# Fetching x on two queues, with fewer warm-up products, eps on VectorE, earlier casts of V and later embedding steps

## The chip, the cores and the metric

The kernel runs on all eight cores of one Trainium2 chip. Every core works on four of the 32 sequences and has its own copies of all weights to load; no core waits for another. The metric is the device time in microseconds of the slowest core. Two runs of the kernel before took 175.65 and 177.06 us, median 176.35.

## The reference

Two layers follow each other on x [32, 128, 512], in fp32, each with a condition vector `emb` [32, 1024] (`cond_2048`), 16 heads of 32:

```python
# layer 0: linear attention
xn = layernorm(x) * norm_scale + norm_bias
q, k, v = xn @ Wq + bq, xn @ Wk + bk, xn @ Wv + bv
k = where(mask, -inf, k); v = where(mask, 0, v)
q = softmax(q, axis=head_dim); k = softmax(k, axis=tokens)
y = q @ (k^T @ v)                                   # per head
scale, shift = split(silu(emb) @ film_emb_W + film_emb_b)
h = layernorm(y) * film_norm * (1 + scale) + shift
x = x + silu(h) @ film_out_W + film_out_b
# layer 1: the same frame, with y = softmax(q k^T + mask) @ v
```

## The kernel before

A core's four sequences are two pairs. A unit u is one pair in one layer: u = 0, 1 are the pairs in layer 0, u = 2, 3 in layer 1. Tokens lie on the 128 partitions for normalization and by-row products; a normalized sequence is turned (transposed by TensorE) to have features on partitions for products with weights. Each fp32 operand of a weight product is split into a rounded upper part and a remainder (`w_hi`, `w_lo`, `xT_hi`, `xT_lo`), and a product is made of three: hi*hi, lo*hi, hi*lo. ScalarE casts the upper parts (`upper`, L528); VectorE forms the remainders of K's and Q's weights of layer 0 (`lower_weight`, L1362), GpSimd those of V, of the output weights and others (L445).

The program has no scheduler: each of the five engines has its instructions in an order written by hand, and semaphores hold them together. Where an engine's instruction waits, all that is written behind it on that engine waits too.

*Loads.* The weights are 32 pieces of 512 KB, sent by SyncE (`load`, L341) through a ring of five `raw` slots; piece i waits until piece i - 5 has been used. Pieces 0 to 5 are the halves of K, Q and V (KW, QW, VW) of layer 0, 6 to 13 the embedding matrix of layer 0, 14 and 15 its output weights (OW), the rest layer 1. SyncE's queue begins with the two halves (sequences) of the first pair of x (L372, L373, the second counted by `x_second_in`), then pieces 0 and 1, the bias rows, pieces 2 to 4, the second pair of x, piece 5 and on. ScalarE's queue begins with three small loads: `cols` (46 KB, columns of biases, scales and the condition), `mask_cols` (2 KB) and `mask_row` (2 KB), L677 to L679.

*The start.* VectorE takes the statistics of the first pair as each half lands (`x_stats`, L1320 to L1325, one call for each sequence s), GpSimd makes 1/sqrt(var + eps) of them in two instructions (`root`: an addition of eps, L405, a power, L407, and for later units a shift, L410), VectorE normalizes (`x_norm`, L1329). Between its normalizations of the first and the second half VectorE has `valid`, an operation on `mask_cols` for which it waits for `mask_cols_in`. TensorE begins with `keep_warm(18)`: 18 products of the identity with itself into an unused bank (L809), turns the first pair (`turn_x`, L819), makes one product that counts the valid tokens (L1204), runs `keep_warm(10)`, and starts K with `k0_first` (L901): a first round of 16 products hi*hi, for which the cast of the second half of K's weights is awaited, then lo*hi, then hi*lo.

*Layer 0 on TensorE from there* (names of calls; second argument s, the sequence of the pair): `q0` (L838 to L865), `embed(0, 0)`, `v_rows(0, 0)`, `embed(0, 2)`, `v_rows(0, 1)`, `turn_x(1, ·)`, `turn_k(0)` (L972), `embed(0, 4)`, `turn_q(0)` (L983), `v_times_k` (L992), `embed(0, 6)`, `k0(1, 0)` (L880), `turn_embedding(0)` (L1093), `q_times_attn` (L1007), `k0(1, 1)`, ... An `embed(0, k)` (L1085) multiplies two embedding pieces with the condition into `bank_t`; after the last ScalarE copies the bank to `xt` (`copy_embedding`, L595), and `turn_embedding` turns it. `turn_q(0)` needs `q_exp` of VectorE and ScalarE and stands behind VectorE's reading of V in time (`v_read_out`, L1413).

*ScalarE's order between the casts of Q and V:* the tanh of the condition, four instructions that clear parts of `q_wide` (`clear_wide`, L675), then the two casts of V (L528), then the load of `wide_rows` (L660).

Of the kernel before, what the change touches and what calls it, by code (L numbers as in the profile page):

```python
# [22 lines left out]
ALU = mybir.AluOpType  # L23
# [4 lines left out]
P = 128  # L28
# [3 lines left out]
HC = H // C  # L32
# [7 lines left out]
EPS = 1e-5  # L40
# [3 lines left out]
KW, QW, VW, OW = range(4)  # L44
# [23 lines left out]

WARM_START, WARM_TURNED = 18, 10

# [9 lines left out]
def need(eng, sem, count):  # L80

    if count > 0:
        eng.wait_ge(sem, count)
# [14 lines left out]
def build():  # L98
# [14 lines left out]
    with ExitStack() as ctx:  # L113
        def sb(name, shape, dt=F32, c=ctx):
            return c.enter_context(nc.sbuf_tensor(name, shape, dt))
# [33 lines left out]
        eps = sb("eps", [P, 2])  # L149
        power = sb("power", [P, 2])  # L150
        stats = sb("stats", [P, 2, 6])
        moments = sb("moments", [P, 2, 2])
        rstd = sb("rstd", [P, 2])
        y_sum = sb("y_sum", [P, 2, H])
        y_stats = sb("y_stats", [P, 2, 2, 6])
# [181 lines left out]
        def _(sp):  # L337
# [34 lines left out]
            sp.dma_start(res[:, 0, 0], x_dram[0][:, 0]).then_inc(x_in[0], 16)  # L372
            sp.dma_start(res[:, 0, 1], x_dram[0][:, 1]).then_inc(x_second_in, 16)  # L373
            load(0)
# [25 lines left out]
        def _(pool):  # L400
            def root(u, s):

                need(pool, x_normed, 2 * (u - 1) + s + 1)
                pool.wait_ge(moments_done, 2 * u + s + 1)
                nc.gpsimd.tensor_tensor(out=rstd[:, s:s + 1], in0=moments[:, s, 1:2], in1=eps[:, 0:1], op=ALU.add).then_inc(eps_added, 1)  # L405
                pool.wait_ge(eps_added, 2 * u + s + 1)
                nc.gpsimd.tensor_tensor(out=rstd[:, s:s + 1], in0=rstd[:, s:s + 1], in1=power[:, 0:1], op=ALU.pow).then_inc(rstd_done, 1)  # L407
                if u > 0:
                    pool.wait_ge(rstd_done, 2 * u + s + 1)
                    nc.gpsimd.tensor_scalar(x_shift[:, s:s + 1], moments[:, s, 0:1], rstd[:, s:s + 1], -1.0,  # L410
                                            ALU.mult, ALU.mult).then_inc(x_shift_done, 1)
# [108 lines left out]
        def _(act):  # L520
# [151 lines left out]
            def clear_wide(part):  # L672

                act.wait_ge(zero_set, 1)
                nc.scalar.activation(part.rearrange("p c s t -> p (c s t)"), zero[:].broadcast_to([P, 2 * C * T]), ACT.Copy).then_inc(wide_cleared, 1)  # L675

            act.dma_start(cols[:], cols_dram).then_inc(cols_in, 16)  # L677
            act.dma_start(mask_cols[:], mask_cols_dram).then_inc(mask_cols_in, 16)
# [16 lines left out]
            nc.scalar.activation(cond_t[:], cols[:, COND:NCOLS], ACT.Tanh, scale=0.5).then_inc(cond_tanh_done, 1)  # L695
            for h in range(HC // 2, HC):
                clear_wide(q_wide[:, h, 0])
                clear_wide(q_wide[:, h, 1])
            upper(0, VW, 0)
            upper(0, VW, 1)  # L700
            wide_load(0)
            k_expose(0, 0)
# [10 lines left out]
            k_read(0, 1)  # L713
            q_read(0)
            copy_embedding(0)
            upper(0, OW, 0)
            upper(0, OW, 1)
# [87 lines left out]
        def _(pe):  # L805
# [404 lines left out]
            v_rows(0, 0)  # L1210
            embed(0, 2)
            v_rows(0, 1)
            turn_x(1, 0)
            turn_x(1, 1)
            turn_k(0)
            embed(0, 4)
            turn_q(0)
            v_times_k(0, 0)
            v_times_k(0, 1)
            embed(0, 6)  # L1220

            k0(1, 0)
            turn_embedding(0)
            q_times_attn(0, 0)
# [87 lines left out]
        def _(dve):  # L1312
            link = chained(dve, chain)

            def x_stats(u, s):
# [8 lines left out]
                nc.vector.memset(idle[:], 0.0)  # L1324
                nc.vector.bn_aggr(moments[:, s, :], stats[:, s, :]).then_inc(moments_done, 1)  # L1325

            def x_norm(u, s):
# [463 lines left out]
```

## Time and profile before

| | us |
|---|---|
| runs | 175.65, 177.06 (median 176.35) |
| profiled execution | 176.42 |
| span of its slowest core (6) | 174.6 |
| spans of cores 0 to 7 | 172.6, 171.7, 173.7, 173.5, 174.4, 172.8, 174.6, 171.2 |
| busy on core 6: PE | 164.8 (94%) |
| VectorE | 123.2 (71%) |
| ScalarE | 87.5 (50%) |
| GpSimd | 61.2 (35%) |

The profile shows one execution, on its slowest core, and the trace holds all eight. PE is TensorE, PEld its weight loads, DVE VectorE, ACT ScalarE, POOL GpSimd, SP SyncE; SPq and ACTq are the DMA queues that SyncE and ScalarE fill. Lines are those of the kernel before. The matmuls are pipelined, so a group's busy time overlaps that of the next by a little; starts are the safer numbers. A product of plain fp32 operands (warm-up, turning, embedding) is two instructions. A span begins with the first instruction of a core and ends with its last.

### The profile page before, as it was taken

The page shows a single profiled execution, that of the slowest core. Times are in us where ns is not written, and L with a number is a line of the kernel's source. Part 1 is how long each engine was busy: PE and PEld are TensorE (multiplying, and loading weights), DVE is VectorE, ACT ScalarE, POOL GpSimd, SP SyncE. Part 2 cuts the span into 40 slices and gives each one's busy share as a digit, 9 for nine tenths or more (in the row PEclk, how much of TensorE's full clock was granted, in tenths as well). Part 3 has the DMA queues.
Part 4 walks back from the last instruction along what each step waited for, and adds up shares of the span by engine and source line. Part 5 has one row for each costly group of instructions (what it writes and reads, how often), then busy time and mean ns, then how long its engine had stood idle before and what let it go on. Part 6 is the DMA issues. An engine that isn't in the chain of part 4 may idle for free.

```text
span 174.6 us, 4190 instructions; the slowest of 8 cores (171.2 to 174.6 us)
## 1 busy us (share of the span) xinstructions
PE 164.8 (94%) x1364; PEld 133.9 (77%) x1364; DVE 123.2 (71%) x279; ACT 87.5 (50%) x140; POOL 61.2 (35%) x99
## 2 busy tenths in 40 slices
PE   5779999999999999599999999999999999999993
PEld 5669986677988878499598567677999777678783
DVE  5479999996588988798597397801372688707793
ACT  4849935565865373961353031864426103862450
POOL 6120097780399626080632220214212920201100
PEclk9987999999999999999999999999999999999999
DMA  4698895988633420616796930000005460000006
GB/s 118 153 312 261 276 348 138 288 293 212 276 120 122 135 109 0 162 78 227 257 276 244 214 116 0 4 0 4 0 4 120 88 154 0 4 2 4 2 0 240
DMA packets 7135, 23.40 MB, mean 134 GB/s; under 512 B 1221, under 2 KB 1477, under 8 KB 6858
## 3 DMA queue, kind: packets, MB, share of 16 engines
q1 hardware_dynamic: 6536, 22.04, 41.8%
q10 hardware_dynamic: 578, 1.10, 2.1%
q8 instruction: 11, 0.18, 0.4%
q14 instruction: 10, 0.08, 0.2%
HBM read 18.94 MB, written 1.05 MB: 114 GB/s over the span
## 4 chain that ended last, share of the span: by engine, by line
PE 68%; DVE 15%; issue 7%; DMA 3%; ACT 2%; POOL 2%; DVEq 1%; ACTq 0%; SPq 0%; POOLq 0%
PE bank_a L880 7%; PE bank_b L880 5%; PE bank_b L1153 4%; PE bank_a L1153 4%; PE bank_t L1085 3%; DMA res<-x 3%; PE bank_a L838 3%; PE bank_a L809 2%; PE bank_y L1048 2%; PE bank_b L838 2%; PE bank_t L838 2%; DVE yz L1500 2%; DVE yz L1477 2%; PE bank_a L901 2%; PE bank_t L901 2%
## 5 line engine op out<-in xcount | busy, mean ns | idle before, releaser
L445 POOL TENSOR_TENSOR w_lo<-raw,w_hi 128x512 fp32r<-128x512 f32 x18 | 24.2, 1372 | 35.4 <-ACT w_hi L528 22.1
L528 ACT CAST w_hi<-raw 128x1024 fp32r<-128x1024 f32 x15 | 15.3, 1047 | 3.2 <-DMA raw<-stream 1.8
L880 PE MATMUL bank_a<-xT_hi,w_hi 128*128 128x256 f32 x48 | 12.5, 293 | 1.2 <-ACT xT_hi L556 1.2
L880 PE MATMUL bank_a<-xT_hi,w_lo 128*128 128x256 f32 x48 | 12.0, 282 | 0.0
L647 ACT ACTIVATE prob<-bank_a,score_off 128x512 f32<-128x512 f32 x8 | 5.4, 686 | 13.0 <-PE bank_a L1157 13.0
L809 PE MATMUL bank_a<-ident 128*128 128x128 f32 x56 | 9.8, 353 | 1.9 <-POOL ident L461 1.9
L451 POOL TENSOR_TENSOR v<-v,cols_sb 128x512 f32<-128x512 f32 x4 | 4.2, 1040 | 19.9 <-DVE v L1416 19.9
L416 POOL TENSOR_TENSOR y_rstd<-y_moments,eps 128x1 f32<-128x1 f32 x8 | 1.5, 191 | 27.2 <-DVE y_moments L1486 27.2
L880 PEld LDWEIGHTS bank_a<-xT_hi,w_hi 128*128 128x128 f32 x48 | 9.1, 191 | 2.3 <-issue 2.3
L809 PEld LDWEIGHTS bank_a<-ident 128*128 128x128 f32 x56 | 9.4, 266 | 1.9 <-issue 1.9
L1500 DVE TENSOR_SCALAR yz<-bank_y,film 128x128 f32<-128x128 f32 x26 | 8.7, 403 | 2.7 <-PE bank_y L1015 2.3
L1473 DVE RECIPROCAL y_sum<-bank_y 128x16 f32<-128x16 f32 (+1 forms) x5 | 1.2, 232 | 13.3 <-PE bank_y L1194 13.3
L431 POOL TENSOR_TENSOR res<-res,wide_rows 128x512 f32<-128x512 f32 x8 | 10.5, 1342 | 0.0
L1362 DVE TENSOR_TENSOR w_lo<-raw,w_hi 128x1024 fp32r<-128x1024 f32 x7 | 9.6, 1405 | 0.0
L880 PEld LDWEIGHTS bank_a<-xT_hi,w_lo 128*128 128x128 f32 x48 | 9.1, 191 | 0.0
L1085 PE MATMUL bank_t<-raw,cond_pad 128*32 128x512 f32 x64 | 8.3, 602 | 0.0
L838 PE MATMUL bank_a<-w_hi,xT_hi 128*128 128x512 f32 x20 | 8.1, 406 | 0.0
L880 PE MATMUL bank_b<-xT_hi,w_hi 128*128 128x256 f32 x32 | 8.1, 285 | 0.0
L880 PE MATMUL bank_b<-xT_hi,w_lo 128*128 128x256 f32 x32 | 8.0, 283 | 0.0
L549 ACT ACTIVATE yz<-yz,y_shift,y_rstd 128x512 f32<-128x512 f32 x6 | 4.9, 813 | 6.0 <-POOL y_shift L423 6.0
L675 ACT ACTIVATE q_wide<-zero 128x1024 fp32r<-128x1024 f32 x8 | 7.9, 1048 | 0.0
L880 PE MATMUL bank_a<-xT_lo,w_hi 128*128 128x256 f32 x48 | 7.8, 284 | 0.1
(272 smaller groups left out, 481.1 us busy)
## 6 DMA issues: line engine op xcount, KB each, us to landing
raw<-stream SPq DMA_DIRECT2D x32, 512.0 KB, 6.0
q_wide<-qT SPq DMA_DIRECT2D x8, 256.0 KB, 4.4
wide_rows<-wide ACTq DMA_DIRECT2D x2, 512.0 KB, 4.6
k_wide<-kT SPq DMA_DIRECT2D x8, 128.0 KB, 2.8
out<-res SPq DMA_DIRECT2D x3, 256.0 KB, 2.2
res<-x SPq DMA_DIRECT2D x2, 256.0 KB, 4.6
res<-x SPq DMA_DIRECT2D x1, 512.0 KB, 12.7
out<-res SPq DMA_DIRECT2D x2, 128.0 KB, 2.1
```

The lines of the kernel that those rows point to most:

```text
L431: nc.gpsimd.tensor_tensor(out=res[:, pair(u), s], in0=res[:, pair(u), s], in1=wide[:, 1], op=ALU.add).then_inc(res_biased, 1)
L445: nc.gpsimd.tensor_tensor(out=w_lo[:, m, 2 * h + j], in0=raw[:, slot_of(i), j * D:(j + 1) * D], in1=w_hi[:, m, 2 * h + j].bitcast(F32), op ...
L528: nc.scalar.copy(w_hi[:, m, 2 * h:2 * h + 2].rearrange("p c d -> p (c d)"), raw[:, slot_of(i)]).then_inc(w_upper, 1)
L675: nc.scalar.activation(part.rearrange("p c s t -> p (c s t)"), zero[:].broadcast_to([P, 2 * C * T]), ACT.Copy).then_inc(wide_cleared, 1)
L809: nc.tensor.matmul(bank_a[:, 1, 0:P], ident[:], ident[:], start=True, stop=True)
L838: nc.tensor.matmul(out, lhs_hi(c, s), w[:, m, c, :], start=(c == 0 and w is w_hi), stop=False)
L880: return nc.tensor.matmul(out, w[:, m, c, f * P:(f + 1) * P], x[:, c].rearrange("p s t -> p (s t)"), start=start, stop=stop)
L901: nc.tensor.matmul(outs[f], w[:, KW, c, f * P:(f + 1) * P], x[:, c].rearrange("p s t -> p (s t)"), start=start, stop=False)
L1085: last = nc.tensor.matmul(bank_t[tile * DH:(tile + 1) * DH, 0], cond_pad[:, k + j, :], raw[:, slot_of(pieces[j]), h * D:(h + 1) * D], star ...
L1153: nc.tensor.matmul(bank, kT[:, ks, c, s, :], q_wide[:, :, qs, c, s, :], start=(k == 0), stop=False)
L1362: nc.vector.tensor_tensor(out=w_lo[:, m, 2 * h:2 * h + 2].rearrange("p c d -> p (c d)"), in0=raw[:, slot_of(i)], in1=w_hi[:, m, 2 * h:2 * ...
L1500: last = nc.vector.tensor_scalar(z[:, s, c], z_bank(u, s, c), film[:, layer(u), 0, c, n:n + 1], film[:, layer(u), 1, c, n:n + 1], ALU.mult ...
```

## The change

The change has five parts.

1. The second half of the first pair of x leaves SyncE's queue. ScalarE issues it, ahead of its three small loads.
2. `keep_warm` runs 14 products instead of 18 at the start and 6 instead of 10 behind the turning.
3. eps is added by VectorE, as the last step of `x_stats`, into a new tile `x_var`; GpSimd's `root` begins with the power.
4. ScalarE casts V's weights one and three `clear_wide` earlier (of four), and the first half of OW ahead of `copy_embedding` instead of behind it.
5. On TensorE embed(0, 2) moves from between the two `v_rows` behind `turn_x(1, ·)`, embed(0, 4) from ahead of `turn_q(0)` behind `v_times_k`, and embed(0, 6) from ahead of k0(1, 0) behind it.

```diff
--- before.py
+++ after.py
@@ -66,7 +66,7 @@
 
 
 
-WARM_START, WARM_TURNED = 18, 10
+WARM_START, WARM_TURNED = 14, 6
 
 
 def layer(u):
@@ -151,6 +151,7 @@
         stats = sb("stats", [P, 2, 6])
         moments = sb("moments", [P, 2, 2])
         rstd = sb("rstd", [P, 2])
+        x_var = sb("x_var", [P, 2])
         y_sum = sb("y_sum", [P, 2, H])
         y_stats = sb("y_stats", [P, 2, 2, 6])
         y_moments = sb("y_moments", [P, 2, 2])
@@ -370,7 +371,6 @@
                 sp.dma_start(out_dram[PAIRS - 1][:, 1, at], res[:, PAIRS - 1, 1, at]).then_inc(stored, 16)
 
             sp.dma_start(res[:, 0, 0], x_dram[0][:, 0]).then_inc(x_in[0], 16)
-            sp.dma_start(res[:, 0, 1], x_dram[0][:, 1]).then_inc(x_second_in, 16)
             load(0)
             load(1)
             sp.wait_ge(rows_cleared, 1)
@@ -401,10 +401,8 @@
             def root(u, s):
 
                 need(pool, x_normed, 2 * (u - 1) + s + 1)
-                pool.wait_ge(moments_done, 2 * u + s + 1)
-                nc.gpsimd.tensor_tensor(out=rstd[:, s:s + 1], in0=moments[:, s, 1:2], in1=eps[:, 0:1], op=ALU.add).then_inc(eps_added, 1)
                 pool.wait_ge(eps_added, 2 * u + s + 1)
-                nc.gpsimd.tensor_tensor(out=rstd[:, s:s + 1], in0=rstd[:, s:s + 1], in1=power[:, 0:1], op=ALU.pow).then_inc(rstd_done, 1)
+                nc.gpsimd.tensor_tensor(out=rstd[:, s:s + 1], in0=x_var[:, s:s + 1], in1=power[:, 0:1], op=ALU.pow).then_inc(rstd_done, 1)
                 if u > 0:
                     pool.wait_ge(rstd_done, 2 * u + s + 1)
                     nc.gpsimd.tensor_scalar(x_shift[:, s:s + 1], moments[:, s, 0:1], rstd[:, s:s + 1], -1.0,
@@ -674,6 +672,7 @@
                 act.wait_ge(zero_set, 1)
                 nc.scalar.activation(part.rearrange("p c s t -> p (c s t)"), zero[:].broadcast_to([P, 2 * C * T]), ACT.Copy).then_inc(wide_cleared, 1)
 
+            act.dma_start(res[:, 0, 1], x_dram[0][:, 1]).then_inc(x_second_in, 16)
             act.dma_start(cols[:], cols_dram).then_inc(cols_in, 16)
             act.dma_start(mask_cols[:], mask_cols_dram).then_inc(mask_cols_in, 16)
             act.dma_start(mask_row[64:65], mask_row_dram).then_inc(mask_row_in, 16)
@@ -693,11 +692,12 @@
             upper(0, QW, 1)
             rows_upper(0)
             nc.scalar.activation(cond_t[:], cols[:, COND:NCOLS], ACT.Tanh, scale=0.5).then_inc(cond_tanh_done, 1)
-            for h in range(HC // 2, HC):
-                clear_wide(q_wide[:, h, 0])
-                clear_wide(q_wide[:, h, 1])
+            clear_wide(q_wide[:, 2, 0])
             upper(0, VW, 0)
+            clear_wide(q_wide[:, 2, 1])
+            clear_wide(q_wide[:, 3, 0])
             upper(0, VW, 1)
+            clear_wide(q_wide[:, 3, 1])
             wide_load(0)
             k_expose(0, 0)
             k_expose(0, 1)
@@ -712,8 +712,8 @@
             k_read(0, 0)
             k_read(0, 1)
             q_read(0)
+            upper(0, OW, 0)
             copy_embedding(0)
-            upper(0, OW, 0)
             upper(0, OW, 1)
             act.wait_ge(rows_done, 3)
             act.wait_ge(mask_rows_done, 1)
@@ -1208,18 +1208,18 @@
             q0(0, 1)
             embed(0, 0)
             v_rows(0, 0)
-            embed(0, 2)
             v_rows(0, 1)
             turn_x(1, 0)
             turn_x(1, 1)
+            embed(0, 2)
             turn_k(0)
-            embed(0, 4)
             turn_q(0)
             v_times_k(0, 0)
             v_times_k(0, 1)
+            embed(0, 4)
+
+            k0(1, 0)
             embed(0, 6)
-
-            k0(1, 0)
             turn_embedding(0)
             q_times_attn(0, 0)
             q_times_attn(0, 1)
@@ -1323,6 +1323,9 @@
                     dve.wait_ge(x_shift_done, 2 * (u - 2) + s + 1)
                 nc.vector.memset(idle[:], 0.0)
                 nc.vector.bn_aggr(moments[:, s, :], stats[:, s, :]).then_inc(moments_done, 1)
+                dve.wait_ge(moments_done, 2 * u + s + 1)
+                need(dve, rstd_done, 2 * (u - 1) + s + 1)
+                nc.vector.tensor_scalar(x_var[:, s:s + 1], moments[:, s, 1:2], EPS, None, ALU.add).then_inc(eps_added, 1)
 
             def x_norm(u, s):
                 dve.wait_ge(rstd_done, 2 * u + s + 1)
```

On ScalarE, at the head of its program, the three small loads and the first clears stand so before:

```order
L677 DMA cols_sb<-cols 128x92
L678 DMA mask_cols_sb<-mask_cols 128x4
L679 DMA mask_row_sb<-mask_row 1x512
L682 ACTIVATE warm_act<-eps 128x1
L675 ACTIVATE k_wide<-zero 128x1024 x4
```

and so in the changed kernel:

```order
L675 DMA res<-x 128x512
L676 DMA cols_sb<-cols 128x92
L677 DMA mask_cols_sb<-mask_cols 128x4
L678 DMA mask_row_sb<-mask_row 1x512
L681 ACTIVATE warm_act<-eps 128x1
```

The load of half of x has come ahead of the others, and each of the three is one place later on that queue.

On TensorE, in layer 0 of the first pair, the difference of the order around the embedding steps (`bank_t<-raw,cond_pad`, four products each), - before and + now. Its first piece runs from the end of `v_rows(0, 1)` (L843) over `turn_x` (L819) and `turn_k` (L972) to `turn_q` (L983):

```order
 L843 MATMUL bank_a<-w_hi,xT_lo 128x512 x4
 L819 MATMUL bank_b<-ident,xt 128x128 x8
+L1085 MATMUL bank_t<-raw,cond_pad 32x512 x4
 L972 MATMUL bank_y<-ident,k_exp 128x128 x8
-L1085 MATMUL bank_t<-raw,cond_pad 32x512 x4
 L983 MATMUL bank_a<-ident,q_exp 128x128 x8
```

Embedding step 2 has come in ahead of `turn_k`, and step 4 is gone from ahead of `turn_q`. The second piece, later on the same engine, runs from the end of `k0(1, 0)` (L880, its bias row L892) to `turn_embedding` (L1093) and the attention products (L1007):

```order
 L880 MATMUL bank_a<-xT_lo,w_hi 128x256 x4
 L892 MATMUL bank_a<-mask_rows,bias_rows 128x256
+L1085 MATMUL bank_t<-raw,cond_pad 32x512 x4
 L1093 MATMUL bank_t<-ident,xt 128x128 x4
 L1007 MATMUL bank_y<-attn,q_expT 128x132 x4
```

Embedding step 6 now stands directly ahead of `turn_embedding`, with nothing of TensorE between them.

## Rows read from the trace of the kernel before

**Rows 1.** Spans and granted clocks of the slowest and the fastest core.

```profile
...
core 6: 174.6 us, clock 0.990
core 7: 171.2 us, clock 0.997
...
```

**Rows 2.** Timeline of TensorE on core 6 (start, us, engine, line, operation, tile<-inputs, count).

```profile
11.21 4.10 PE L809 MATMUL bank_a<-ident 128*128 128x128 f32 x20
...
15.07 0.36 PE L901 MATMUL bank_a<-xT_hi,w_hi 128*128 128x256 f32 x1
...
21.36 1.09 PE L852 MATMUL bank_b<-w_hi,xT_hi 128*128 128x512 f32 x4
...
38.06 1.09 PE L983 MATMUL bank_a<-ident,q_exp 128*128 128x128 f32 x8
...
46.24 0.36 PE L880 MATMUL bank_a<-xT_hi,w_hi 128*128 128x256 f32 x1
```

**Rows 3.** Timeline of TensorE on core 7, second warm-up set and M.

```profile
9.23 2.48 PE L809 MATMUL bank_a<-ident 128*128 128x128 f32 x20
...
42.78 0.36 PE L880 MATMUL bank_a<-xT_hi,w_hi 128*128 128x256 f32 x1
```

**Rows 4.** Timeline of SyncE's DMA issues on core 6, the first three microseconds.

```profile
1.50 0.41 SPq L373 DMA_DIRECT2D res<-x  x1
...
1.95 0.91 SPq L341 DMA_DIRECT2D raw<-stream  x2
```

**Rows 5.** DMA issues of core 6 (tile, queue, count, KB, us to landing).

```profile
res<-x SPq DMA_DIRECT2D x1, 256.0 KB, 6.0
...
mask_cols_sb<-mask_cols ACTq DMA_DIRECT2D x1, 2.0 KB, 6.2
...
raw<-stream SPq DMA_DIRECT2D x1, 512.0 KB, 9.5
```

**Rows 6.** DMA issues of core 7: half of x, mask, pieces 0 and 1.

```profile
res<-x SPq DMA_DIRECT2D x1, 256.0 KB, 3.8
...
mask_cols_sb<-mask_cols ACTq DMA_DIRECT2D x1, 2.0 KB, 4.0
...
raw<-stream SPq DMA_DIRECT2D x1, 512.0 KB, 7.7
...
raw<-stream SPq DMA_DIRECT2D x1, 512.0 KB, 8.4
```

**Rows 7.** Timeline of VectorE on core 6; in brackets idle time before and its releaser.

```profile
9.91 0.55 DVE L1329 TENSOR_SCALAR xt<-res,moments,rstd 128x512 f32<-128x512 f32 x1 [0.77 <-POOL rstd L407]
...
22.08 1.27 DVE L1562 TENSOR_SCALAR none_left<-none_left 128x4 f32<-128x4 f32 x1
...
35.05 1.29 DVE L1413 TENSOR_TENSOR v<-bank_a,wide_rows 128x512 f32<-128x512 f32 x2
...
45.19 0.18 DVE L1551 SCALAR_TENSOR_TENSOR one_plus<-emb,cols_sb 128x16 f32<-128x16 f32 x1
...
45.47 0.17 DVE L1552 TENSOR_TENSOR film_shift<-emb,cols_sb 128x16 f32<-128x16 f32 x1
```

**Rows 8.** Stretch of TensorE, core 6: length, busy (count), granted clock, DMA, GB/s.

```profile
12.00:15.00 3.00, 3.00 (x17) 0.50 1.05 302
```

**Rows 9.** Timeline of ScalarE on core 6: K's second cast, the embedding's copy.

```profile
13.05 1.05 ACT L528 CAST w_hi<-raw 128x1024 fp32r<-128x1024 f32 x1
...
41.10 0.59 ACT L595 COPY xt<-bank_t 128x512 f32<-128x512 f32 x1 [0.84 <-PE bank_t L1085]
```

**Rows 10.** Timeline of GpSimd on core 6: V's lowering, an addition of eps.

```profile
22.02 5.04 POOL L445 TENSOR_TENSOR w_lo<-raw,w_hi 128x512 fp32r<-128x512 f32 x4 [12.22 <-ACT w_hi L528]
...
68.35 0.19 POOL L405 TENSOR_TENSOR rstd<-moments,eps 128x1 f32<-128x1 f32 x1 [0.43 <-DVE moments L1325]
```

**Rows 11.** Timeline of TensorE on core 0, embed(0, 2).

```profile
29.43 1.07 PE L1085 MATMUL bank_t<-raw,cond_pad 128*32 128x512 f32 x8 [1.29 <-DMA raw<-stream]
```

**Rows 12.** Timeline of VectorE on core 7, the reading of V.

```profile
32.45 1.29 DVE L1413 TENSOR_TENSOR v<-bank_a,wide_rows 128x512 f32<-128x512 f32 x2
```

## The prediction

> **What bounds the kernel now.** I read the spans of the eight cores first. The measured time is that of the slowest core: core 6 spans 174.6 us, core 7 only 171.2 [rows 1]. Both run the same program, so I looked for the place where they part, and took one milestone: M, the first product of k0(1, 1), the first row of TensorE (PE in the rows) on `bank_a` behind the attention products of pair 0. It stands at 46.24 on core 6 [rows 2] and at 42.78 on core 7 [rows 3]. The gap of 3.46 us is the gap of the spans (3.4), and what follows M lasts 128.4 us on both (174.6 - 46.24, 171.2 - 42.78). So all that sets the slowest core apart happens before M, and I sum only the change of M and what the new instructions add behind it. Outside the span lie 176.42 - 174.6 = 1.8 us; the profiled 176.42 is 0.07 above the median of the runs, 176.35.
>
> Why core 6 is late shows in its landings. The second half of x was issued at 1.50 [rows 4] and took 6.0 us, so it was there at 7.5 [rows 5]; on core 7 it took 3.8 and was there at 5.3 [rows 6]. VectorE therefore normalized the second half only at 9.91 on core 6 [rows 7]. TensorE then ran ten warm-up products (two instructions each) in 4.10 us, which took 2.48 on core 7 [rows 2, 3], since the granted clock was 0.50 (1.2 of 2.4 GHz) there [rows 8]. k0_first began at 15.07, although its last operand of the first round, the cast of the second half of K's weights, was ready at 13.05 + 1.05 = 14.10 [rows 9]. From there to M TensorE on core 6 has no gap worth counting.
>
> **Part 1: two queues for x, and who pays.** Taking the second half off SyncE's queue issues it 0.45 us earlier and moves the two weight loads behind it up by as much. But on ScalarE's queue it now stands ahead of `cols`, `mask_cols` and `mask_row`. The rows say what that means. `mask_cols`, 2 KB, landed 6.2 us after issue where the second half of x took 6.0, and 4.0 where it took 3.8 [rows 5, 6]: second on its queue, it lands 0.2 us behind what is second on the other, however small it is, as if the queues were served in turn. With x ahead of it, it is third, and SyncE's third is weight piece 1. Pieces 0 and 1 took 7.7 and 8.4 us on core 7, issued at about 1.95 and 2.4 [rows 4, 6], so they land at 9.65 and 10.8. `mask_cols` thus lands between 5.5 (as on core 7 now, if the turn doesn't hold) and 10.8 on such a core, 11.9 on one like core 6 (piece 1: 2.4 + 9.5 [rows 5]). I take 9.6, the landing of piece 0: the small packets count as many as the large ones, but a queue with tiny packets catches up whenever the other stalls. VectorE waits for `mask_cols` ahead of the second normalization, so that starts at 9.6 + 0.26 (hand-over 0.1, the mask's operation 0.16, an estimate) = 9.86, against 9.91 on core 6 now. On the slow core nothing is won; on the fast ones about 2 us are lost, and all eight become alike.
>
> The Trainium skill, "DMA: Bandwidth & Descriptors", section "Issuing engines are not separate DMA queues", says that transfers from several engines share the same 16 DMA engines and that a second issuer saves only issue time. The landing of `mask_cols` agrees, 0.2 us behind a transfer of another queue. By that rule alone, without the wait for `mask_cols`, the sum below would end 0.45 lower, at 176.6.
>
> **Part 2: fewer warm-up products.** Four of the second set go: 4 x 0.41 = 1.64 us at the slow clock. TensorE is free at 13.43, and k0_first is then bound by its operands. At full clock its 52 products take 21.36 - 15.07 = 6.29, 0.121 each [rows 2]; at half clock 0.242. Eight from 13.43 at half clock end at 15.37, the next eight at 16.34; now the sixteen end at 17.0. M gains **0.7**. Bounds: 0 if the clock stays low longer (rival 2), 1.0 if the 14.10 of the cast alone counts. The four dropped at the start lie in idle time ahead of x and are worth nothing, unless the clock answers (rival 2).
>
> **Part 3: eps on VectorE.** An operation that waits for its predecessor starts 0.28 after it (45.19 to 45.47 [rows 7]), so each of the eight additions costs VectorE about 0.28, and up to 1.27 when GpSimd is busy: a 128x4 operation took that long beside GpSimd's lowering of V [rows 7, 10]. In pair 1 two of them, 0.56 to 2.5, stand in a queue that ends with the reading of V at 35.05 + 1.29 = 36.34 [rows 7]. TensorE would come to turn_q at 38.06 - 1.0 (embed(0, 4) now behind it) - 0.7 = 36.36, and VectorE would be done at 36.34 + 0.56 = 36.9, so M would be 0.5 worse; but with GpSimd's lowering over earlier one operation like that of 1.27 would take 0.17, as small ones do at 45.47, and VectorE would be done at 35.8. I take that: the additions are hidden there. In pair 2 GpSimd waited for VectorE's moments (68.35 [rows 10]): it saves its own addition, 0.33 with the hand-over (its row of 0.19 and as much again as an estimate), and VectorE pays 0.28 twice: +0.2. In pair 3 the second addition stands ahead of the maxima for which TensorE waits: 0 to 0.28, I take 0.2. Together **+0.4**.
>
> **Part 4: V cast earlier.** The first cast moves ahead of three clears, the second ahead of one. GpSimd's lowering, 22.02 to 27.06 [rows 10], starts up to 3 us sooner (three clears of 1.05 each, as the cast of the same shape takes [rows 9]), and so do the loads it frees. On core 6 nobody waited for either, so 0. On core 0 TensorE stood 1.29 us for a load ahead of embed(0, 2) [rows 11]; that goes, but core 0 doesn't set the time.
>
> **Part 5: embedding steps later.** They cost 1.07 each [rows 11] wherever they stand. But embed(0, 6) now comes right ahead of turn_embedding, and between them ScalarE has to copy the bank: 0.59, with a hand-over of some 0.15 ahead of it and one behind (an estimate: VectorE's 0.28 between starts less its 0.18 of work [rows 7], and a little more across engines), **+0.9** on every core. Today k0(1, 0) covers it. The copy also stands behind the cast of the first half of OW; if that piece lands late, more. The loads that these steps free (pieces 13 to 18) are issued up to 3 us later against the products; I leave that at 0, since their casts wait for k0(1, 1).
>
> **Sum.** -0.7 + 0.4 + 0.9 = +0.6: 176.42 + 0.6 = **177.0 us**, M at 46.4.
>
> **Rivals.** *1, faster: `mask_cols` isn't late.* For it speaks that it is 2 KB; against it that it never beat x by its size. Then the second normalization comes on all cores as on core 7. There VectorE ends V's reading at 32.45 + 1.29 = 33.74 [rows 12]; with 0.56 for the additions turn_q starts at 34.3, and M follows 8.18 (38.06 to 46.24 [rows 2]) + 1.0 + 0.9 later, at 44.4: 44.4 + 128.4 + 0.4 + 1.8 = 175.0.
>
> *2, slower: the clock.* TensorE's row of warm-up ends four products sooner and, if x's second half waits for `mask_cols`, stands idle until about 10. On core 6 the clock was 0.50 from 12 to 15 [rows 8], within the second set, and k0_first's products went at full rate from 15.07 on, behind 4.10 us of products without a break [rows 2]. With six products instead of ten less work runs without a break ahead of k0_first, and its waits for casts are new holes. A drop costs 4.10 - 2.48 = 1.6 us for ten products [rows 2, 3]; a second one, over k0_first, takes away Part 2's gain and about that much more is possible: 177.0 + 1.6 = 178.6. It decides if the clock is still 0.50 beyond 16.5.
>
> The Trainium skill, "TensorE: Matmul & The Clock Gate", Part 1, says that the slow clock is the default and activity releases it. The 0.50 of core 6 agrees; no run here shows it with six products yet.
>
> *3: x doesn't come earlier on slow cores and nothing waits longer.* Then Parts 2, 3 and 5 alone remain, the same 177.0; it is no case of its own.
>
> **Chances.** Forecast 0.45 (176.2 to 177.8 by its bounds: gain 0 to 1.0, VectorE 0.5 worse or not, `mask_cols` 0.5 either way), rival 1 0.32, rival 2 0.15, the rest 0.08 between rivals 1 and the forecast. The range to 80%: from 174.3, rival 1 less the 0.7 by which the runs of before lie from their median, to rival 2's 178.6. Two per cent, about what a measurement of this kernel can tell from no change, is 3.5 us; even rival 1 stays within. Faster 0.04, within 0.92, slower 0.04.
>
> **What would show it.** The first mask operation of VectorE: at 9 or later and ended by a DMA, Part 1 holds; at 8, rival 1. The last row of k0_first against the clock: Part 2 or rival 2. A gap of 0.9 ahead of turn_embedding on every core: Part 5. M within 45.8 to 47 on the slowest core, and 128.8 behind it: the sum. I am wrong if `mask_cols` lands with x, or if the embedding's copy is covered.

## The result, and the profile after

The changed kernel took **183.69 us** (median of 11 runs) where the kernel before took 176.12 on the same chips (10 runs): a ratio of 1.0418, 95% interval 1.0385 to 1.0451. It is 4.2% slower; forecast were 177.0 and no change, range 174.3 to 178.6. In some executions one die shows a lower clock; the ratios here and below leave those out, the medians don't.

The spans of the cores, the slowest and the fastest:

```profile
core 4: 179.8 us, clock 0.981
core 5: 181.7 us, clock 0.980
```

All eight lie within 2 us: what was late on core 6 before [rows 1] is now late on all. The same milestones on TensorE of core 5 (timeline: start, us, engine, line, operation, tile<-inputs, count, in brackets the idle time before and its releaser; L1085 is an embedding step, L819 at 38.78 turn_x(1, ·), L983 turn_q, L1093 turn_embedding, the last row M):

```profile
14.85 2.81 PE L809 MATMUL bank_a<-ident 128*128 128x128 f32 x12
17.41 0.36 PE L901 MATMUL bank_a<-xT_hi,w_hi 128*128 128x256 f32 x1
23.73 1.09 PE L852 MATMUL bank_b<-w_hi,xT_hi 128*128 128x512 f32 x4
...
38.78 1.06 PE L819 MATMUL bank_b<-ident,xt 128*128 128x128 f32 x8 [2.28 <-DVE q_exp L1405]
39.77 1.06 PE L1085 MATMUL bank_t<-raw,cond_pad 128*32 128x512 f32 x8
...
41.70 1.04 PE L983 MATMUL bank_a<-ident,q_exp 128*128 128x128 f32 x8
...
50.10 0.63 PE L1093 MATMUL bank_t<-ident,xt 128*128 128x128 f32 x4 [0.91 <-ACT xt L593]
...
52.28 0.37 PE L880 MATMUL bank_a<-xT_hi,w_hi 128*128 128x256 f32 x1
```

M has gone from 46.24 [rows 2] to 52.28. TensorE, which had no gap worth counting between k0_first and M in the kernel before, waits 2.28 us for VectorE's `q_exp` ahead of turn_x(1, ·) and 0.91 for ScalarE's copy ahead of turn_embedding. The landings on core 5 (DMA issues: tile, queue, count, KB, us to landing; issued at 1.07, 1.96 and 1.99; `raw` is weight piece 1):

```profile
res<-x ACTq DMA_DIRECT2D x1, 256.0 KB, 5.9
...
raw<-stream SPq DMA_DIRECT2D x1, 512.0 KB, 10.6
mask_cols_sb<-mask_cols ACTq DMA_DIRECT2D x1, 2.0 KB, 10.8
```

The second half of x is there at 7.0, but `mask_cols` only at 12.8, 0.2 behind piece 1 (10.4 to 12.8 over the eight cores). VectorE on core 5, from its first normalization on:

```profile
9.34 0.55 DVE L1332 TENSOR_SCALAR xt<-res,moments,rstd 128x512 f32<-128x512 f32 x1
12.88 0.17 DVE L1615 TENSOR_SCALAR valid<-mask_cols_sb 128x4 f32<-128x4 int32 x1 [3.00 <-DMA mask_cols_sb<-mask_cols]
12.99 0.55 DVE L1332 TENSOR_SCALAR xt<-res,moments,rstd 128x512 f32<-128x512 f32 x1
...
22.87 1.78 DVE L1589 SCALAR_TENSOR_TENSOR bias_rows<-rows_hi,row_is_lo,rows_raw 128x512 fp32r<-128x512 f32 x1
24.58 1.28 DVE L1573 SCALAR_TENSOR_TENSOR cond_t<-cond_t,cols_sb 128x32 f32<-128x32 f32 x1
25.97 1.13 DVE L1575 TENSOR_SCALAR cond_pad<-cond_t 128x32 f32<-128x32 f32 x1
...
30.22 0.15 DVE L1328 TENSOR_SCALAR x_var<-moments 128x1 f32<-128x1 f32 x1 [0.17 <-DVE moments L1325]
...
37.94 0.69 DVE L1405 TENSOR_TENSOR q_exp<-bank_b,q_max 128x512 f32<-128x512 f32 x1
```

The same operations of VectorE on core 6 of the kernel before:

```profile
19.33 0.74 DVE L1586 SCALAR_TENSOR_TENSOR bias_rows<-rows_hi,row_is_lo,rows_raw 128x512 fp32r<-128x512 f32 x1
19.99 0.18 DVE L1570 SCALAR_TENSOR_TENSOR cond_t<-cond_t,cols_sb 128x32 f32<-128x32 f32 x1
20.28 0.18 DVE L1572 TENSOR_SCALAR cond_pad<-cond_t 128x32 f32<-128x32 f32 x1
...
32.75 0.69 DVE L1402 TENSOR_TENSOR q_exp<-bank_b,q_max 128x512 f32<-128x512 f32 x1
```

and its turn_x(1, ·) on TensorE, with no wait:

```profile
35.23 1.03 PE L819 MATMUL bank_b<-ident,xt 128*128 128x128 f32 x8
```

From these rows the whole loss can be laid out, slowest core against slowest core:

| stretch | before, core 6 | after, core 5 | change |
|---|---|---|---|
| start of the second normalization | 9.91 | 12.99 | +3.08 |
| from there to the last `q_exp` that turn_x(1, ·) needs | 22.84 | 24.95 | +2.11 |
| from there to turn_x(1, ·) | 2.48 | 0.84 | -1.64 |
| from turn_x(1, ·) to M | 11.01 | 13.50 | +2.49 |
| behind M | 128.4 | 129.4 | +1.0 |
| span | 174.6 | 181.7 | +7.1 (the rows add up to 7.04) |

VectorE came 5.19 later (3.08 + 2.11). TensorE had 1.64 to spare there; the rest went on to it.

GpSimd's lowering of V ran beside the three slow operations of VectorE (timeline of GpSimd, core 5):

```profile
22.52 5.78 POOL L443 TENSOR_TENSOR w_lo<-raw,w_hi 128x512 fp32r<-128x512 f32 x4 [12.23 <-ACT w_hi L526]
```

The granted clock, in two stretches of core 5 and one of core 7 (from:to, length, TensorE busy and instructions, granted clock, DMA share, GB/s):

```profile
10.00:18.00 8.00, 4.95 (x27) 0.57 0.79 258
18.00:23.00 5.00, 5.00 (x44) 1.00 0.58 161
```

```profile
10.00:18.00 8.00, 6.38 (x51) 1.00 0.78 241
```

and in two more, of core 0 and of core 5:

```profile
16.00:18.00 2.00, 2.00 (x11) 0.50 0.03 12
```

```profile
16.00:18.00 2.00, 2.00 (x14) 0.65 0.39 158
```

On core 5 the clock fell while TensorE waited for the normalization (0.50, that is 1.2 GHz, from 12 to 16), and it was back when k0_first began at 17.41: k0_first lasts 6.32 to the first product of q0 (23.73), as long as before (6.29). On cores 0 to 4 the low clock reached into k0_first; on core 0 it lasts 7.48 (15.63 to 23.11). On core 7 the clock never fell there. From the second normalization to the last `q_exp` it is nevertheless 24.95 on core 0 as on core 5, and 24.50 on core 7: a slower k0_first is hidden behind VectorE. (Core 7 spans 180.9 all the same, since its clock fell later; the experiments come to that.)

### The profile page after: what moved, and what is told of

It is laid out like the page before. It is cut to its first block, busy times and chain, and to the rows that moved or that the text cites. A ratio compares the mean times of both kernels' runs of the same rounds, so it can differ in the third digit from the quotient of the medians.

```text
span 181.7 us, 4164 instructions; the slowest of 8 cores (179.8 to 181.7 us)
## 1 busy us (share of the span) xinstructions
PE 164.9 (91%) x1348; PEld 133.3 (73%) x1348; DVE 125.8 (69%) x287; ACT 87.7 (48%) x140; POOL 60.2 (33%) x91
## 4 chain that ended last, share of the span: by engine, by line
PE 54%; DVE 19%; issue 10%; DMA 6%; ACT 5%; SPq 1%; POOL 1%; DVEq 1%; ACTq 0%; POOLq 0%
PE bank_a L880 7%; DMA raw<-stream 6%; PE bank_b L880 5%; PE bank_b L1153 3%; PE bank_a L1153 3%; PE bank_t L1085 3%; PE bank_y L1048 2%; PE bank_b L838 2%; PE bank_a L838 2%; PE bank_t L838 2%; DVE yz L1480 2%; ACT w_hi L526 2%; DVE stats L1320 1%; DVE y_stats L1484 1%; DVE k_sum L1392 1%
## 5 line engine op out<-in xcount | busy, mean ns | idle before, releaser
L443 POOL TENSOR_TENSOR w_lo<-raw,w_hi 128x512 fp32r<-128x512 f32 x18 | 24.9, 1410 | 36.2 <-ACT w_hi L526 22.1
L880 PE MATMUL bank_a<-xT_hi,w_hi 128*128 128x256 f32 x48 | 12.5, 293 | 1.2 <-ACT xT_hi L554 1.2
L880 PE MATMUL bank_a<-xT_hi,w_lo 128*128 128x256 f32 x48 | 12.0, 282 | 0.0
L880 PEld LDWEIGHTS bank_a<-xT_hi,w_hi 128*128 128x128 f32 x48 | 9.1, 190 | 2.3 <-issue 2.3
L809 PE MATMUL bank_a<-ident 128*128 128x128 f32 x40 | 8.7, 410 | 1.9 <-POOL ident L459 1.9
L809 PEld LDWEIGHTS bank_a<-ident 128*128 128x128 f32 x40 | 8.4, 321 | 1.9 <-issue 1.9
L405 POOL TENSOR_TENSOR rstd<-x_var,power 128x1 f32<-128x1 f32 x8 | 4.6, 575 | 14.9 <-DVE x_var L1328 14.9
L880 PEld LDWEIGHTS bank_a<-xT_hi,w_lo 128*128 128x128 f32 x48 | 9.1, 190 | 0.0
L1085 PE MATMUL bank_t<-raw,cond_pad 128*32 128x512 f32 x64 | 8.3, 602 | 0.0
L880 PE MATMUL bank_b<-xT_hi,w_hi 128*128 128x256 f32 x32 | 8.1, 286 | 0.0
L880 PE MATMUL bank_b<-xT_hi,w_lo 128*128 128x256 f32 x32 | 8.0, 283 | 0.0
L880 PE MATMUL bank_a<-xT_lo,w_hi 128*128 128x256 f32 x48 | 7.8, 284 | 0.1
## 6 DMA issues: line engine op xcount, KB each, us to landing
res<-x SPq DMA_DIRECT2D x1, 512.0 KB, 13.6
```

The source lines that it names most:

```text
L443: nc.gpsimd.tensor_tensor(out=w_lo[:, m, 2 * h + j], in0=raw[:, slot_of(i), j * D:(j + 1) * D], in1=w_hi[:, m, 2 * h + j].bitcast(F32), op ...
L809: nc.tensor.matmul(bank_a[:, 1, 0:P], ident[:], ident[:], start=True, stop=True)
L880: return nc.tensor.matmul(out, w[:, m, c, f * P:(f + 1) * P], x[:, c].rearrange("p s t -> p (s t)"), start=start, stop=stop)
L1085: last = nc.tensor.matmul(bank_t[tile * DH:(tile + 1) * DH, 0], cond_pad[:, k + j, :], raw[:, slot_of(pieces[j]), h * D:(h + 1) * D], star ...
```

## The experiments

Two theories were set against each other: V, that VectorE is late and has no slack, so that TensorE waits for it; and C, that the slow clock over k0_first is the cause. The runs were timed on several chips; where a run and the change stand on different ones, they are compared by their ratios to the kernel before. All runs at a glance:

| run | us | before, same chip | ratio (95%) |
|---|---|---|---|
| the change again | 183.26 | 175.47 | 1.0445 (1.0410 to 1.0481) |
| part 1 alone on the kernel before | 178.49 | 175.23 | 1.0222 (1.0153 to 1.0290) |
| part 1 undone | 181.67 | 175.23 | 1.0391 (1.0346 to 1.0437) |
| part 2 undone | 183.40 | 175.23 | 1.0486 (1.0454 to 1.0518) |
| part 3 undone | 181.42 | 175.47 | 1.0331 (1.0308 to 1.0354) |
| V's casts (part 4) undone | 181.85 | 175.47 | 1.0352 (1.0318 to 1.0386) |
| part 5 undone | 181.06 | 175.23 | 1.0343 (1.0293 to 1.0394) |
| masks later | 182.56 | 175.47 | 1.0398 (1.0359 to 1.0438) |
| masks later, part 5 undone | 178.74 | 176.16 | 1.0160 (1.0098 to 1.0221) |
| the same, casts and eps undone too | 176.52 | 176.13 | 1.0015 (0.9987 to 1.0043) |
| part 2 alone on the kernel before | 177.10 | 176.16 | 1.0004 (0.9961 to 1.0046) |
| a new start on the kernel before | 176.63 | 176.16 | 1.0020 (0.9985 to 1.0055) |
| `mask_cols` ahead of x (one execution) | 184.70 | 176.16 | |

The change itself, as the measure for the others:

> The changed kernel itself, unchanged, beside the others on the same chip, so that each undone part is compared with it and not with a time from another chip. Expected: as much above the kernel before as in its own runs, ratio about 1.042, some 183 us.

It was as slow as in its first runs, 7.8 us above the kernel before on that chip.

**Part 1 alone.** On the kernel before, the load of x's second half taken out of SyncE's program and put ahead of ScalarE's loads:

```diff
-            sp.dma_start(res[:, 0, 1], x_dram[0][:, 1]).then_inc(x_second_in, 16)
+            act.dma_start(res[:, 0, 1], x_dram[0][:, 1]).then_inc(x_second_in, 16)
             act.dma_start(cols[:], cols_dram).then_inc(cols_in, 16)
```

> The kernel before with part 1 of the change alone: the second half of x goes to the head of ScalarE's queue, everything else is left. Theory V (VectorE is late and has no slack): `mask_cols` lands right behind weight piece 1 (about 10.4 to 12.8 us as in the changed kernel, against 5.1 to 7.7 before), so the second normalization starts about 3 us later on the slowest core. With the embedding steps in their old places TensorE still has about 1.6 us of slack ahead of turn_x(1, .) that VectorE can use up, so the time rises by about 1.5 us only: 177.5 to 178.5, where the whole change costs 7.5. Theory C (the slow clock over k0_first is the cause): ten warm-up products keep the clock, so no more than 0.5 us slower, 176 to 176.7.

It is 3.3 us slower. Theory V's expected 1.5 was missed: VectorE is late as it has it, but TensorE meets that at the turning of the first pair and not ahead of turn_x(1, ·). Theory C is out as the first cause, since it allows no more than 176.7 with ten products. TensorE of the slowest core (3; last row the start of k0_first):

```profile
12.75 0.63 PE L819 MATMUL bank_t<-ident,xt 128*128 128x128 f32 x4 [3.99 <-DVE xt L1329]
...
13.46 4.01 PE L809 MATMUL bank_a<-ident 128*128 128x128 f32 x20
...
17.22 0.36 PE L901 MATMUL bank_a<-xT_hi,w_hi 128*128 128x256 f32 x1
```

TensorE waits 3.99 us for the normalization that waits for the mask, runs ten products at the slow clock, and begins k0_first 2.15 later than core 6 before (15.07). Behind it TensorE has no gap on any core, with the embedding steps in their old places, so it carries its own delay; the 1.6 of slack were VectorE's and don't help here.

**Part 1 undone** in the changed kernel (the reverse of that diff).

> The changed kernel with part 1 undone: both halves of x on SyncE's queue again, the three small loads first on ScalarE's. Parts 2 to 5 stay. Theory V: the second normalization is back at about 8 to 10 us, VectorE's whole row moves up by 3 us, and as TensorE waits for VectorE ahead of turn_x(1, .) the time falls by about 3: 180.4. The other 4 us of the loss stay with parts 3 to 5. Theory C: six warm-up products alone let the clock fall, so most of the loss stays, 182 to 183.7.

By the ratios (1.0391 for the change's 1.0418 and 1.0445) 0.5 to 0.9 us came back, where about 3 were expected. VectorE did come earlier (second normalization at 7.8 to 9.5), but TensorE then waited longer ahead of turn_x(1, ·). Core 1:

```profile
33.16 1.94 PE L819 MATMUL bank_b<-ident,xt 128*128 128x128 f32 x8 [2.63 <-DVE q_exp L1405]
35.03 1.78 PE L1085 MATMUL bank_t<-raw,cond_pad 128*32 128x512 f32 x8
36.74 1.09 PE L972 MATMUL bank_y<-ident,k_exp 128*128 128x128 f32 x8
```

```profile
33.00:37.00 4.00, 3.84 (x18) 0.57 0.00 2
```

Behind a wait of 2.63 the granted clock is 0.57, and turn_x and embed(0, 2) take 1.94 and 1.78 where 1.06 is usual. This happened on seven of the eight cores, and on two (3 and 7) of the changed kernel itself: a second fall of the clock that neither theory had.

**Part 5 undone**, with the embedding's copy on ScalarE ahead of the cast of OW again:

```diff
             v_rows(0, 0)
+            embed(0, 2)
             v_rows(0, 1)
             turn_x(1, 0)
             turn_x(1, 1)
-            embed(0, 2)
             turn_k(0)
+            embed(0, 4)
             turn_q(0)
...
-            embed(0, 4)
+            embed(0, 6)
             k0(1, 0)
-            embed(0, 6)
```

> The changed kernel with part 5 undone: the three embedding steps in their old places on TensorE, and the embedding's copy ahead of the cast of OW again. Theory V: VectorE is as late as in the changed kernel and TensorE waits for it ahead of turn_x(1, .), but embed(0, 2) now runs in that wait and embed(0, 6) is covered by k0(1, 0); from turn_x(1, .) to M it is 11.0 us again instead of 13.5, so the time falls by about 2.5: 181.0. By the step of the prediction (a step costs 1.07 wherever it stands, and only the copy's 0.9 is new) it would fall by 0.9: 182.8.

By the ratios (1.0343 for 1.0418 and 1.0445) 1.3 to 1.8 us came back, between the prediction's 0.9 and theory V's 2.5. The path did as theory V has it. Core 2, turn_x(1, ·) and turn_embedding; M follows at 48.64, 10.96 behind the first, where the changed kernel has 13.50:

```profile
37.68 1.07 PE L819 MATMUL bank_b<-ident,xt 128*128 128x128 f32 x8 [1.16 <-DVE q_exp L1405]
...
46.49 0.60 PE L1093 MATMUL bank_t<-ident,xt 128*128 128x128 f32 x4
```

The wait for VectorE is 1 us shorter because embed(0, 2) runs in it, and the copy is covered. Not all of the 2.5 reached the time: on the slowest core (6, span 179.8) M stands at 48.39, but 131.4 lie behind it (129.4 on core 5 of the changed kernel), with a granted clock of 0.89 from 60 to 80. The order of the copy and the cast of OW plays no part: in the changed kernel, on core 5, the cast ended at 46.58 and the copy began at 49.37, when embed(0, 6) was done.

**Part 2 undone:**

```diff
-WARM_START, WARM_TURNED = 14, 6
+WARM_START, WARM_TURNED = 18, 10
```

> The changed kernel with part 2 undone: 18 and 10 warm-up products again. Theory V: k0_first is not what anybody waits for (VectorE reads its result only at 27 on the slowest core, 3.9 us behind its end), so four more products cost or give nothing: 183.7, between 183.2 and 184.2. Theory C: the clock stays or comes back earlier, and the time falls by 1.6 us or more, to 182 or less.

183.40, as theory V has it. With ten products k0_first ran at the full clock on all eight cores of the profiled execution, with six on three, and the time did not fall: theory C is out. Core 1, whose clock never fell (mean 1.000), spans 179.5, and core 2, where it fell ahead of k0_first, 180.6; of these 1.1 us 0.55 are its later second normalization (11.38 and 10.83). So the first fall of the clock is worth about 0.5 us.

**Masks later.** VectorE takes the two mask operations behind the splitting of x, TensorE counts behind k0_first:

```diff
             x_norm(0, 0)
-            dve.wait_ge(mask_cols_in, 16)
-            nc.vector.tensor_scalar(valid[:], mask_cols[:], 1.0, None, ALU.not_equal).then_inc(valid_done, 1)
             x_norm(0, 1)
...
             x_parts(0)
+            dve.wait_ge(mask_cols_in, 16)
+            nc.vector.tensor_scalar(valid[:], mask_cols[:], 1.0, None, ALU.not_equal).then_inc(valid_done, 1)
...
```

> The changed kernel with the second half of x still at the head of ScalarE's queue, but nothing of the start waits for the masks any more: VectorE normalizes the second half, scales and splits x first, and takes the two mask operations behind that, and TensorE counts the valid tokens behind k0_first. Theory V (the loss of part 1 is the wait for `mask_cols`, not the place of x): the second normalization starts at 7.4 to 9.9 us as with x on one queue, VectorE's row moves up by 3 us, and the time falls by about 2, as much as with x back on SyncE's queue (183.69 to 181.67): 181.0 to 182.0. Rival D (two queues slow all loads of the start down, the masks are only one of them): little changes, 183 to 184.

The second normalization starts at 7.8 to 9.9, as with x on one queue: it was late for the mask, and rival D is out as the cause of that. The time falls by 0.7 only, where about 2 were expected: the clock fell again behind the longer wait. The slowest core (1):

```profile
36.02 1.08 PE L819 MATMUL bank_b<-ident,xt 128*128 128x128 f32 x8 [2.59 <-DVE q_exp L1405]
37.02 1.94 PE L1085 MATMUL bank_t<-raw,cond_pad 128*32 128x512 f32 x8
38.89 1.78 PE L972 MATMUL bank_y<-ident,k_exp 128*128 128x128 f32 x8
```

**V's casts undone** (the copy of the embedding stays behind the cast of OW):

```diff
             clear_wide(q_wide[:, 2, 0])
-            upper(0, VW, 0)
             clear_wide(q_wide[:, 2, 1])
             clear_wide(q_wide[:, 3, 0])
-            upper(0, VW, 1)
             clear_wide(q_wide[:, 3, 1])
+            upper(0, VW, 0)
+            upper(0, VW, 1)
```

> The changed kernel with V's two casts behind the four clears again; the rest of the change stays. In the changed kernel GpSimd's lowering of V runs beside VectorE's bias row and the two operations on the condition, which take 1.0 us longer each than in the kernel before; in the kernel before it ran beside the mask operations, two of which took 1.0 us longer. So 3 against 2: if VectorE's lateness is what TensorE waits for (theory V), the time falls by up to 1.0: 182.7 to 183.7. By the prediction's part 4 (worth nothing either way) 183.4 to 184.0. If the earlier casts helped the loads, it rises above 184.

1.4 lower, so theory V, and somewhat more than its 1.0. On core 4 VectorE's `cond_t` is short again, and two mask operations are long, as before:

```profile
21.91 0.18 DVE L1572 SCALAR_TENSOR_TENSOR cond_t<-cond_t,cols_sb 128x32 f32<-128x32 f32 x1
...
25.16 1.14 DVE L1565 TENSOR_TENSOR valid<-valid,none_left 128x4 f32<-128x4 f32 x1
```

**eps undone**: GpSimd's addition (L405 before) comes back, and on VectorE

```diff
-                nc.vector.tensor_scalar(x_var[:, s:s + 1], moments[:, s, 1:2], EPS, None, ALU.add).then_inc(eps_added, 1)
```

> The changed kernel with eps added by GpSimd again. Two additions of pair 1 lengthen VectorE's row by 0.73 us ahead of the operation for which turn_x(1, .) waits, and behind M TensorE's gaps ahead of turn_x(2, .) and in unit 3 are 0.35 and 0.4 longer than in the kernel before. Theory V: both come back, so the time falls by 1.5: 182.2. By the prediction's part 3 (hidden in pair 1, 0.4 later) it falls by 0.4: 183.3.

1.8 lower: theory V's 1.5, not the prediction's 0.4. Behind M (50.70 on core 5, of a span of 179.1) lie 128.4 us again. In pair 1 the two statistics stand 0.92 us apart (core 5) where the changed kernel has 1.29 (29.04 to 30.33):

```profile
28.18 0.69 DVE L1322 BATCH_NORM_STATS2 stats<-res 128x6 f32<-128x512 f32 x1
...
29.10 0.69 DVE L1322 BATCH_NORM_STATS2 stats<-res 128x6 f32<-128x512 f32 x1
```

**Masks later and part 5 undone together**, the two diffs above.

> The changed kernel with two parts mended at once: the masks out of the way of the start (as in the run with the masks later) and the embedding steps in their old places. Each alone gave 0.7 and 2.2 us against the changed kernel on one chip. Theory V with the second fall of the clock (in the run with the masks later TensorE waited 2.6 us ahead of turn_x(1, .), and on the slowest cores the granted clock then fell to 0.50 over embed(0, 2) and turn_k, which cost 1.65 us): embed(0, 2) now fills the wait, the clock does not fall, and from turn_x(1, .) to M it is 11.0 us instead of 13.5 to 15.2. So more than the sum: M at about 47.3 on the slowest core, 178.6 us, 4.7 below the changed kernel. If the parts simply add up, 180.4.

178.74. Against the kernel before on the same chips it is 2.6 slower, the change was 7.6 to 7.8: some 5 us come back (by about 1 either way, after the interval), where the two alone gave 0.7 and 1.3 to 1.8. On the slowest core (7) the wait is 0.89, and over it and what follows the clock stays, as on the other seven:

```profile
37.11 1.07 PE L819 MATMUL bank_b<-ident,xt 128*128 128x128 f32 x8 [0.89 <-DVE q_exp L1405]
...
48.09 0.36 PE L880 MATMUL bank_a<-xT_hi,w_hi 128*128 128x256 f32 x1
```

**What is left.** These two, with the diffs of V's casts and of eps as well, so that of the change there stay x on two queues and 14 and 6 products:

> The changed kernel with the wait for the masks out of the way, eps on GpSimd, V's casts and the embedding steps in their old places. Of the change there stay x on two queues and 14 and 6 warm-up products. If the causes found so far (masks, V's casts, eps, embedding steps, and the fall of the clock that their waits bring) account for the whole loss, it runs like the kernel before, 175.5 to 176.7, a ratio of 0.997 to 1.004. Worked out from the run with the masks later and the steps back (178.74): eps behind M gives 1.0 back, eps ahead of turn_x(1, .) and the casts 0.7 and 1.1, of which TensorE can use 0.9, its wait there: 176.8. If x on two queues costs by itself, it stays above 177.5.

Ratio 1.0015, with 1 in its interval: masks, V's casts, eps and embedding steps, with the falls of the clock that their waits bring, are the whole loss, as far as the interval tells (up to 0.8 us). Two queues for x cost nothing by themselves, and gain nothing.

**Part 2 alone** on the kernel before (14 and 6 for 18 and 10), and **a new start** for it (22 and 6, with the diff of the masks later, x on one queue):

> The kernel before with part 2 alone, 14 and 6 warm-up products. The prediction's part 2: 0.7 us faster on a core with the slow clock, 0 to 1.0, so 174.8 where the kernel before takes 175.5. Its rival (the clock falls over k0_first when there are fewer products): slower by up to 1.6, 177.

> The kernel before, x on one queue, with a start that takes up what the runs showed: 22 products in the first warm-up set, so that TensorE idles less ahead of turn_x, 6 in the second, and the mask operations of VectorE and the counting product of TensorE behind the work that K waits for. Nothing else of the change. Theory: k0_first starts 0.9 to 1.5 us earlier on the slowest core, and VectorE has the slack for it ahead of turn_x(1, .) (1.6): 174.3 to 174.9, a ratio of 0.993 to 0.997. If the gain is lost to VectorE, 175.5.

Neither differs from the kernel before. The 0.7 us of part 2 were not found in the time, though the interval reaches almost that far (0.9961); the new start's expected 0.5 to 1.2 us were not found either, and why they got lost was not followed up. No version here beats the kernel before.

**`mask_cols` ahead of x** on ScalarE's queue:

```diff
+            act.dma_start(mask_cols[:], mask_cols_dram).then_inc(mask_cols_in, 16)
             act.dma_start(res[:, 0, 1], x_dram[0][:, 1]).then_inc(x_second_in, 16)
             act.dma_start(cols[:], cols_dram).then_inc(cols_in, 16)
-            act.dma_start(mask_cols[:], mask_cols_dram).then_inc(mask_cols_in, 16)
```

> The changed kernel with `mask_cols` ahead of the second half of x on ScalarE's queue (then x, `cols`, `mask_row`). It tells what sets a landing. If a transfer lands with the one in the same place on the other queue: `mask_cols` lands within 0.3 us of the first half of x (4.2 to 6.6), and the second half of x, now second, lands with or shortly before weight piece 0 (8 to 9.3), so the second normalization is only 1 to 3 us earlier than in the changed kernel. If large transfers simply share the bandwidth, the second half of x lands with the first half, at 4.5 to 7, as in the changed kernel, and the second normalization at 7.5 to 9.9.

Core 1 (issued at 1.06, 1.07, 1.51, 1.51):

```profile
res<-x SPq DMA_DIRECT2D x1, 256.0 KB, 2.9
mask_cols_sb<-mask_cols ACTq DMA_DIRECT2D x1, 2.0 KB, 3.1
...
raw<-stream SPq DMA_DIRECT2D x1, 512.0 KB, 9.6
res<-x ACTq DMA_DIRECT2D x1, 256.0 KB, 9.7
```

The mask now lands with the first half of x, and the second half of x with weight piece 0 (`raw`): one place back on its queue, x lands at 11.2 on this core, where it took until 7.0 on core 5 of the changed kernel. The place decides here, not the size. VectorE gains nothing: its second normalization starts at 9.6 to 13.6, on average 0.3 us earlier than in the changed kernel, where 1 to 3 were expected, and on the slowest core later.

## Why the prediction was wrong

- **Part 1, the failed term.** The mechanism was right, that `mask_cols` becomes third and VectorE waits for it. The size was not: "I take 9.6, the landing of piece 0" was a concession to its 2 KB; that a queue of small packets catches up is shown by no run. The 9.6 was also core 7's landing, set against the 9.91 of core 6, where piece 0, issued at 1.95, took 8.7:

```profile
raw<-stream SPq DMA_DIRECT2D x1, 512.0 KB, 8.7
```

That is 10.65, so even by this choice the slow core would have lost 1 us, and the sum put it at nothing. `mask_cols` landed right behind piece 1, the place that the same paragraph had named, at 10.4 to 12.8; the upper bound of 11.9 was passed too, since piece 1 itself came at 12.6 on core 5. The second normalization at 12.99 instead of 9.86 is 3.1 us, on the core that sets the time. The Trainium skill, "DMA: Bandwidth & Descriptors", section "Issuing engines are not separate DMA queues", says that a second issuer saves only issue time; this agrees: x left 0.43 earlier (1.07 for 1.50) and gained 0.5 on the slow core, 7.0 for 7.5.
- **The sum had the wrong queue for its path.** M was summed along TensorE, with VectorE met at turn_q alone. The meeting point is some steps earlier: turn_x(1, ·) writes into `bank_b` and so waits until VectorE has read Q's product out of it into `q_exp`. VectorE has hardly a gap from the second normalization to there, so each of its delays arrives in full once 1.64 of slack is used.
- **Part 3** ("the additions are hidden there", +0.4 in all): 0.73 in pair 1, exposed, and behind M 1.0, of which the gap of TensorE ahead of turn_x(2, ·), 0.86 for 0.54, is a third. Undoing it gave 1.8.
- **Part 4** ("0"): GpSimd's lowering did start earlier against VectorE's work, but ran beside three other operations of VectorE (1.78, 1.28 and 1.13 for 0.74, 0.18 and 0.18), not beside none. The relief on which part 3 leaned did not come; against the 2.1 that two operations lost before, it is 0.9 more. Undoing it gave 1.4.
- **Part 5** ("1.07 each [rows 11] wherever they stand"): the copy's gap is 0.91 on every core, as forecast. But embed(0, 2) left a place where TensorE had to wait for VectorE anyway and came behind the wait, so its 1.0 was added in full. Two steps stood between turn_x(1, ·) and M before, three now.
- **Part 2** (-0.7): k0_first ends at 23.73 on core 5, VectorE reads it at 27.02; a gain there reaches nobody. On the kernel before it wasn't found either.
- **Rival 2, the clock**, came true over k0_first on cores 0 to 4, not on the slowest core, and cost little where it was looked for: over k0_first it was hidden behind VectorE, and only turn_x of the first pair showed it (VectorE's work behind the second normalization came 0.46 later). What hurt was not foreseen: a long wait ahead of turn_x(1, ·), and a slow clock behind it (about 1.65 from turn_x to M: 15.2 on cores 3 and 7 for 13.5).

The chances were set over what could happen to single terms. Three of the terms (parts 1, 3 and 4) and embed(0, 2) of part 5 hang on one thing, VectorE late and without slack, so they fell together and out of the range.

## What to carry to other kernels

Before costing a moved step, find for each meeting of two engines which of them waits there, and redo that after each part of the change: filler is free only while it stands ahead of a wait. A small load can land as late as a large one issued beside it, so count its place in the order of issue and who waits for it. A place ahead is paid by the load that moves back (x, with `mask_cols` ahead of it); a wait that isn't needed yet is better moved behind other work. Undoing parts one by one misleads where a wait that grows slows what follows: two parts undone together gave some 5 us, alone 0.7 and 1.3 to 1.8.

## What was unexpected in the hardware

- The first landings followed the order of issue over both queues, whatever the size: 2 KB issued at 1.99 landed 0.2 behind 512 KB issued at 1.96 (core 5 of the changed kernel), and issued at 1.07 it landed at 4.2 (core 1 of the last run). Served in turn and served in one line by issue time both fit these runs; they don't tell them apart.
- Some of VectorE's operations on operands in SBUF (the tiles other than the banks, which lie in PSUM) lose about 1.0 us each while GpSimd subtracts from SBUF to SBUF: `valid`, 128x4, took 1.14 instead of 0.16. The Trainium skill, "SBUF — State Buffer", section "Who interferes with whom", says that a VectorE instruction with two SBUF inputs contends with a GpSimd instruction that reads SBUF; `cond_t` and `valid` agree, with 1.28 and 1.14. `cond_pad`, with one tensor as its input, lost as much (1.13 for 0.18), while the statistics (`stats<-res`, 0.68 at 24.58 on core 6 of the kernel before) beside the same subtraction lost nothing, nor did VectorE's reads of PSUM (`k_max`, 0.41). What sets these apart was not tried.
- The granted clock fell behind TensorE's wait ahead of turn_x(1, ·) on many cores but not on all: in the run with the masks later on five of eight, though each of the eight waited 2.5 to 2.6 us. Where useful work ran in the wait (masks later, part 5 undone; at most 1.6 us left) it fell on none.
